# A fused attention and expert layer: value products move to the odd pairs, projections and turns to the even ones

### Which function is being tuned?

```python
xn = _layernorm(x)
qkv = xn @ qkv_w.T + qkv_b                  # split into q, k, v: 16 heads of 8
q, k = apply_rope(q, cos, sin), apply_rope(k, cos, sin)
scores = jnp.einsum('bhqd,bhkd->bhqk', q, k) / math.sqrt(Hd)
attn = jax.nn.softmax(jnp.where(causal, min, scores), axis=-1)
out = jnp.einsum('bhqk,bhkd->bhqd', attn, v)
attention = out.reshape(B, S, D) @ out_w.T + out_b
# experts: softmax gate on xn, top 2 of 8, shares normalised to 1
h = gelu(xf @ w1[e] + b1[e]);  y = h @ w2[e] + b2[e]
return x + attention + weighted_sum_of_the_two_chosen(y)
```

### Which lines change?

The value products move from behind pairs 0, 2, 4 to behind pairs 1, 3, 5. The Q, K, V and output projections and the turn of the attention result move from behind pairs 1 and 3 to behind pairs 0 and 2. The turn of a group's result (N) moves from behind pair 5 to behind pair 4, and VectorE's normalising of it with it. ScalarE's order follows: the bias copies of the projections one pair earlier, the copy of po behind the exponentials of pair 5 instead of pair 4. Two expert buffers in PSUM (y_ps) swap their order, and VectorE's first expert copies stay at pair 5.

```diff
--- before.py
+++ after.py
@@ -29,7 +29,7 @@
 NEG = -1e38
 SLOTS = 2
 ST_BANKS = 3
-N_AT = 5
+N_AT = 4
 PAIRS = 6
 
 CHUNKS = [[(0, 0, 512)], [(0, 1, 384)], [(0, 2, 256), (256, 3, 128)]]
@@ -106,9 +106,9 @@
                 out.append(("S", i, p))
             if p == N_AT and period > 1:
                 out.append(("N", i))
-            if p == 1 and i == 2 and n + 1 < NB:
+            if p == 0 and i == 2 and n + 1 < NB:
                 out.append("V")
-            if p == 3 and i == 3 and n > 0:
+            if p == 2 and i == 3 and n > 0:
                 out.append("OP")
             if n == 0 and i == 0 and p in XT_BESIDE:
                 out.append(("XT", POOL_NORM + XT_BESIDE.index(p)))
@@ -126,9 +126,9 @@
     for i in range(NI):
         for pair in range(PAIRS):
             out += [("T", i, pair, h) for h in range(2)]
-            if pair in (1, 3) and i < 2 and n + 2 < NB:
+            if pair in (0, 2) and i < 2 and n + 2 < NB:
                 out.append(("QK"[i], pair // 2))
-            if pair == 3 and i == 2 and n > 0:
+            if pair == 2 and i == 2 and n > 0:
                 out.append("AT")
     return out
 
@@ -255,7 +255,7 @@
         po = ctx.enter_context(nc.psum_tensor("po", [P, 512], F32))
 
         first = slot(("S", 0, 0), Batch(EXPERTS_AT))[0]
-        h_ps, y_ps, xT_ps = [st[:, k] for k in range(2)], [st[:, 2], wk[:, 1 - first, 0]], [po, wk[:, 1 - first, 1]]
+        h_ps, y_ps, xT_ps = [st[:, k] for k in range(2)], [wk[:, 1 - first, 0], st[:, 2]], [po, wk[:, 1 - first, 1]]
 
         xg_dram = nc.dram_tensor("xg_dram", (BLOCKS * P, D), F32, kind="Internal").ap()
         y_dram = nc.dram_tensor("y_dram", (RUN * P, D), F32, kind="Internal").ap()
@@ -752,19 +752,19 @@
                         act.wait_ge(lead_ready, 1)
                         nc.scalar.activation(lead[:, :], lead[:, :], ACT.Exp).then_inc(lead_exp_ready, 1)
                     exps(b, i, 0)
-                    exps(b, i, 1)
                     if i < 2 and most:
                         evac_qk(b.plus(2), i, halves=(0,))
+                    exps(b, i, 1)
                     exps(b, i, 2)
-                    exps(b, i, 3)
                     if i < 2 and most:
                         evac_qk(b.plus(2), i, halves=(1,))
                     if i == 2 and b.n > 0:
                         evac_at(b.plus(-1), b, None)
+                    exps(b, i, 3)
                     exps(b, i, 4)
+                    exps(b, i, 5)
                     if i > 0 or b.n > 0:
                         evac_o(b if i else b.plus(-1), (i - 1) % NI)
-                    exps(b, i, 5)
 
             def turn(k):
 
@@ -925,7 +925,7 @@
                 dve.wait_ge(wk_full[bank], n)
 
                 dve.wait_ge(out_bias_added, NB)
-                wait(dve, results_added, added_by(NI * (b.n + 1) + 3, 3) if key_b else 2 * NT)
+                wait(dve, results_added, added_by(NI * (b.n + 1) + 3, 2) if key_b else 2 * NT)
                 row = b.at(TJ * b.n, TJ)
                 t = acc[:, row:row + TJ, :] if isinstance(row, int) else acc[:, bass.ds(row, TJ), :]
                 nc.vector.tensor_tensor(t, wk[:, bank, 0, :].rearrange("p (j d) -> p j d", j=TJ), t,
@@ -1147,23 +1147,23 @@
                             maxima(period + AHEAD, b, i, pair, None, pair == 1)
                         if period + 1 == NI * EXPERTS_AT and pair in (3, 4):
                             read_expert(pair - 3)
-                        if period + 1 == NI * EXPERTS_AT and pair == N_AT:
+                        if period + 1 == NI * EXPERTS_AT and pair == PAIRS - 1:
                             first_w1()
                         if pair == N_AT and period > 1:
                             norm(b if i > 1 else b.plus(-1), ("N", i), b, (i - 2) % NI)
-                        if period + 1 == NI * EXPERTS_AT and pair == N_AT:
+                        if period + 1 == NI * EXPERTS_AT and pair == PAIRS - 1:
                             first_w2()
                         if pair == 1 and more:
                             dve.wait_ge(first_reduced, period + 2)
                         if pair == 1 and period + 1 < GROUPS:
                             max_rows(period + 1, ("S", i, 1), b)
-                        if pair == 1 and i == 2 and b.n + 1 < NB:
+                        if pair == 0 and i == 2 and b.n + 1 < NB:
                             put_v(b.plus(1), "V", b, None)
                         if period == 0 and pair in (3, 5):
                             split_qk(b1, pair // 4)
                         if pair == 2 and i in (2, 3) and b.n + 2 < NB:
                             split_qk(b.plus(2), i - 2)
-                        if pair == 3 and i == 3 and b.n > 0:
+                        if pair == 2 and i == 3 and b.n > 0:
                             add_out(b.plus(-1), b)
                         if b.n < 2:
                             route_beside(PAIRS * period + pair)
@@ -1401,15 +1401,15 @@
                         scores(g_q, b, i, pair, None, period + 1 if pair == 1 and period + 1 < GROUPS else None, period)
                         if pair == N_AT and (i > 1 or b.n > 0):
                             turn_o(b if i > 1 else b.plus(-1), ("N", i), b, (i - 2) % NI)
-                        if pair == 1 and i == 2 and b.n + 1 < NB:
+                        if pair == 0 and i == 2 and b.n + 1 < NB:
                             project_v(b.plus(1), "V", b)
-                        if pair % 2 == 0 and weighs:
+                        if pair % 2 == 1 and weighs:
                             weigh(prev, (i - 1) % NI, ((0,), (1,), (2, 3))[pair // 2])
-                        if pair in (1, 3) and i < 2 and b2.n < NB:
+                        if pair in (0, 2) and i < 2 and b2.n < NB:
                             project(b2, i, halves=(pair // 2,))
-                        if pair == 3 and i == 3 and b.n > 0:
+                        if pair == 2 and i == 3 and b.n > 0:
                             project_out(b.plus(-1), b)
-                        if pair == 3 and i == 2 and b.n > 0:
+                        if pair == 2 and i == 2 and b.n > 0:
                             turn_attn(b.plus(-1), b)
                         if period == 0 and pair in XT_BESIDE:
                             turn_x(POOL_NORM + XT_BESIDE.index(pair))
```

### Where does the old version spend its time?

How to read it: one execution, slowest core, us unless ns; L and a number is a source line. 1 busy time by engine, 2 the same in 40 slices (tenths; PEclk the granted TensorE clock), 3 DMA queues, 4 the chain that set the end, 5 groups by cost and what they waited for, 6 DMA issues and landing times.

```text
span 580.9 us, 13582 instructions
## 1 busy us (share of the span) xinstructions
PE 504.4 (87%) x4563; PEld 321.9 (55%) x4563; DVE 408.5 (70%) x814; ACT 327.7 (56%) x826; POOL 223.3 (38%) x237
## 2 busy tenths in 40 slices
PE   6967878798888899879999999999888988889886
PEld 4623334334434443469999999996444444444434
DVE  6966557788777867755656566665797898878833
ACT  1301554465665566556666666666755655665673
POOL 4499520058878878100000000000771583333350
PEclk8965798899999999979999999999999999999998
DMA  8260263221352254432222222220312423311121
GB/s 230 52 185 3 76 177 102 65 67 38 115 169 88 65 155 124 169 79 64 70 65 67 66 65 68 63 63 26 86 45 80 105 57 92 108 51 44 32 62 38
DMA packets 57987, 49.01 MB, mean 84 GB/s; under 512 B 8144, under 2 KB 47312, under 8 KB 57808
## 3 DMA queue, kind: packets, MB, share of 16 engines
q1 hardware_dynamic: 42768, 33.20, 20.7%
q0 software_dynamic: 4096, 8.40, 4.9%
q10 hardware_dynamic: 11072, 6.75, 4.2%
HBM read 17.44 MB, written 16.19 MB: 58 GB/s over the span
## 4 chain that ended last, share of the span: by engine, by line
PE 63%; DVE 20%; issue 6%; ACT 4%; SPq 2%; DMA 2%; ACTq 1%; DVEq 1%
PE st L1433 11%; PE po L1272 11%; PE st L1217 11%; DVE nm L884 9%; PE st L1238 7%; PE wk L1442 5%; PE st L1442 5%; PE wk L1255 4%; ACT probs L733 4%; PE st L1292 3%; DVE nm L882 3%; SPq L412 2%; PE wk L1242 1%; ACTq L412 1%; PE wk L1229 1%
## 5 line engine op out<-in xcount | busy, mean ns | idle before, releaser
L733 ACT ACTIVATE probs<-st 128x384 f32<-128x384 f32 (+1 forms) x384 | 181.0, 523 | 154.2 <-PE st L1238 143.5
L884 DVE TENSOR_REDUCE nm<-wk 128x2 f32<-128x1024 f32 (+2 forms) x161 | 170.6, 1062 | 51.1 <-PE wk L1255 45.5
L1217 PE MATMUL st<-stack 32*128 32x512 f32 (+3 forms) x512 | 93.0, 397 | 49.9 <-DVE nm L884 30.2
L1217 PEld LDWEIGHTS st<-stack 32*128 32x128 f32 x512 | 45.1, 185 | 137.0 <-ACT probs L733 86.6
L780 ACT ACTIVATE scratch<-st,scratch 128x128 f32<-128x128 f32 x284 | 81.2, 369 | 49.8 <-PE st L1433 49.8
L1229 PE MATMUL wk<-stack 32*128 32x512 f32 (+3 forms) x512 | 92.6, 399 | 8.5 <-ACTq L672 4.1
L566 POOL TENSOR_TENSOR scratch<-scratch,rope_sb 128x512 f32<-128x512 f32 x14 | 17.9, 1277 | 198.8 <-ACT scratch L665 192.0
L1272 PE MATMUL po<-probs,v_sb 128*9 128x512 f32 (+3 forms) x1024 | 87.6, 438 | 0.0
L631 POOL DMA_INDIRECT late<-y_dram,place x64 | 60.7, 949 | 67.6 <-DVE acc L1138 56.6
L1433 PE MATMUL st<-scratch 128*128 128x128 f32 x568 | 79.9, 285 | 4.2 <-ACT scratch L773 3.0
L1433 PEld LDWEIGHTS st<-scratch 128*128 128x128 f32 x568 | 70.5, 195 | 8.1 <-issue 3.5
(11 more groups left out here) (129 smaller groups left out, 623.7 us busy)
## 6 DMA issues: line engine op xcount, KB each, us to landing
stack<-halves SPq DMA_DIRECT2D x92, 128.0 KB
xg_dram<-late ACTq DMA_DIRECT2D x12, 384.0 KB, 4.8
late<-xg_dram SPq DMA_DIRECT2D x71, 64.0 KB, 1.8
y_dram<-scratch SPq DMA_DIRECT2D x71, 64.0 KB, 1.6
xn_room<-in_w_dram SPq DMA_DIRECT2D x1, 2064.0 KB, 8.8
acc<-in_x_dram SPq DMA_DIRECT2D x8, 256.0 KB, 5.6
w_sb<-in_w_dram SPq DMA_DIRECT2D x8, 256.0 KB
stack<-zeros SPq DMA_DIRECT2D x28, 64.0 KB
```

The lines of the kernel that those rows point to most:

```text
L733: nc.scalar.activation(probs[i % 2][:, 2 * gp + h, at:at + w], st[:, n % ST_BANKS, 0:w], ACT.Exp, scale=SCALE).then_inc(st_free, 1)
L884: nc.vector.tensor_reduce(dst, src, AX.X, ALU.max, negate=True).then_inc(wk_free[w], 1)
L1217: last = nc.tensor.matmul(st[:, (n + h) % ST_BANKS, col:col + width], k[r, i_k, kt * P:kt * P + P], q[r, i_k, kt * P:S], start=piece == 0, ...
```

### What were the times without the change?

| | |
|---|---|
| time of three runs | 580.74, 587.35, 590.98 us; median 587.35 us |
| profiled execution | 582.67 us, span 580.9 us |
| TensorE matmul busy (PE) | 504.4 us, 87% |
| VectorE busy (DVE) | 408.5 us, 70% |
| ScalarE busy (ACT) | 327.7 us, 56% |
| GpSimd busy (POOL) | 223.3 us, 38% |
| chain that ended last | PE 63%, DVE 20%, issue 6%, ACT 4% |
| mean granted TensorE clock | 0.952 of full speed |

### Did it help?

The kernel now needs 2.7% more time.

The changed kernel takes 600.76 us (median of 596.19 to 606.02) against 585.62 us for the kernel before: a ratio of 1.0272, with a 95% interval of 1.0214 to 1.0330. It is slower, by about 15 us. The profiled execution after took 598.25 us with a span of 596.4 us, 15.5 us more than the one before.

The account below looks back on a forecast made before the run. TensorE was taken to set the pace where the change acts. Gains of 2.0 + 1.2 + 1.2 + 1.2 = 5.6 us, against about 1 us at the end and about 1 us for unfilled pairs, net 3.6: 583.7 us, between 575 and 592.

Parts of the forecast that it names:

- the moves remove no work: Whole kernel: the change removes no work; in plain periods every pair keeps one piece of filler, only of the other parity.
- TensorE sets the pace where the change acts: Plain group periods: TensorE is busy 10.22 of 11.02 us, and the difference is waits for VectorE to empty a slot.
- V ahead of pair 1 and the output projection ahead of pair 3 wait less: First half: V periods gain about 0.5 us four times, output projection periods 0.4 us three times.
- 0.2 us for each of six periods: Second half: VectorE also adds expert results and its own chain binds, so only 0.2 us of gain per period, 1.2 in all.
- the same wait stands before pair 5: Plain periods: the 0.70 us wait before the next period's first scores moves before pair 5; 0.1 us gain in 12 periods.
- The forecast's sentence on the other side: Every period: pair 3's maxima come too late for N; 0.4 us in 30 periods, 599.4 us; slower by over 2% 0.07.
- routing work and GpSimd can be left out: Not a stated step: the prediction's sum has no term for routing work or GpSimd.
- about 1 us is exposed at the end: End of the kernel: po is copied after the last exponentials, a loss of about 1 us.
- The forecast's further 1 us: Last two batches: unfilled even pairs cost about 1 us.

### Why was the prediction wrong?

The forecast was 583.7 us, between 575 and 592, a little faster than before. Measured were 600.76 us against 585.62, a ratio of 1.0272 (1.0214 to 1.0330).

**The main cause** is the new place of N, the turn of a group's result: behind pair 4 of the six pairs of a period, in an order in which the other pieces moved too. The PSUM slot that N takes there is freed by VectorE's maxima of pair 3. VectorE reaches those late wherever the split of Q and K (a cast and a subtraction), the addition of the output projection or routing work is queued ahead of them. In the changed kernel N waited for maxima 15 times, 15.1 us in total; before it had waited once, 0.29 us. Against that, the waits of the pairs' scores for maxima fell from 30.2 to 18.4 us, so the price of N's place is not these 15.1 us; it is read from runs that differ in that place alone. In the 14 periods behind the experts, at a clock of 0.99 to 1.00, the changed kernel took 155.48 us, with N put back behind pair 5 149.27, and before the change 153.41: N's place cost 6.2 us there and turned a gain of 4.1 us into a loss of 2.1. With GpSimd's scatters delayed in both, it cost the same (155.60 us against 149.30). Moving N alone in the old kernel made the whole 1.46% slower (1.0146, 1.0066 to 1.0226). In batches 1 and 2 a second thing came in: the split slid into GpSimd's rotation of Q and K. With N put back and GpSimd's scatters delayed so that split and rotation don't meet, the ratio fell from 1.0272 to 1.0065; with N back alone it was 1.0197, with the scatters alone 1.0171. So these two together are about three quarters of the loss. The two single intervals overlap, and moving N alone also brought the split into the rotation, so how the loss divides between them is not settled.

Point by point:

- *That the moves remove no work* held: the count of matmuls is the same, and all other engines' busy times agree within 1.1 us. *That TensorE sets the pace where the change acts* is doubtful in batches 1 and 2, where a higher clock gave little back (below).
- *That V ahead of pair 1 and the output projection ahead of pair 3 wait less* held in part. The output projection's wait of 1.32 us behind the experts went. At the V projection there, waits of 0.45 and 0.42 us became one of 0.47; ahead of the experts, where the forecast had put about 0.5 us of gain, 0.60 us only fell to 0.54 (batch 3). With N put back, the 14 periods behind the experts gained 4.1 us; the forecast had kept 0.2 us for each of six periods there.
- *That with N behind pair 4 "the same wait stands before pair 5", at a gain of 0.1 us in each plain period, is the step that failed.* In a plain period the wait is where the forecast put it (0.58 us ahead of pair 5, instead of 0.71 us a pair later), yet the first such period behind the experts took 11.16 us instead of 11.01. With N put back it took 10.74, and with N moved alone in the old order 10.77: either part gains, and together they lose. In the other periods there are two waits. N first waits for pair 3's maxima (0.67 and 0.88 us in the V and output periods of one batch behind the experts), then pair 5 waits for pair 4's (0.50 us). The forecast saw that the split and the addition delay pair 3's maxima, but charged it as a smaller gain in the output periods only.
- *The forecast's sentence on the other side*, 0.4 us of new wait for N in each of 30 periods and 599.4 us, had this mechanism. That its time came near the measured one is luck: N waited in 15 periods, 1.0 us each, while the scores waited 11.8 us less, and two thirds of the loss lie in batches 1 and 2, where the overlap with GpSimd had its part.
- *That routing work and GpSimd can be left out* was not said, but the sum had no term for them, and that was wrong. Of the 15.5 us that the span grew, 10.5 lie in the eight periods of batches 1 and 2. In batch 1 the split had ended 0.26 us ahead of GpSimd's rotation. In the changed kernel VectorE was 3.7 us later there and GpSimd 0.8, so the cast and the subtraction took 1.33 and 1.64 us instead of 0.42 and 0.69, and N waited 2.27 us. The overlap alone, brought about in the old order by delaying scatters, cost little (1.0043, 1.0011 to 1.0076).
- *That about 1 us is exposed at the end* was too small, though by less than it seems. The stretch of the last two periods and the end took 28.8 us instead of 26.0. In all traces with the value products at the odd pairs this is 27.1 to 29.0 us, in those with them at the even pairs 25.2 to 26.0. Some of it goes with the clock: at 0.97 to 0.98 it is 27.06 us against 25.20 and 25.80, so 1.3 to 1.9 us. The forecast's further 1 us, for unfilled pairs in the last two batches, would lie partly here.

The Trainium skill's page "SBUF — State Buffer", section "Summary: rules for kernel authors", says that where a VectorE instruction has two SBUF inputs and the GpSimd instruction reads SBUF, the second to issue fully blocks until the first finishes. The trace of the changed kernel fits that roughly: the subtraction issued at 148.91 us, GpSimd's addition ran from 148.66 to 150.00 us, and the subtraction ended at 150.55 us.

The granted clock looked like the cause and wasn't the main one. Matmuls were busy 10.4 us longer, and the mean clock fell from 0.952 to 0.936. With idle transposes ahead of N in the five periods with the longest waits, the clock of batches 1 and 2 rose from 0.90 to 0.98. That stretch became 3.1 us shorter, of the 10.5 us that it had lost, but the kernel stayed at 1.0286 (1.0223 to 1.0349). Behind the transposes N still waited for maxima each time (0.42 to 2.39 us), so they did not hold it up. A likely reading, only argued, is that VectorE's chain sets the pace there, so that faster matmuls mostly wait longer for it. As a stretch of a single trace can differ by 2 to 3 us by chance, this bounds the clock's price only roughly.

About 0.65% stays when N's place and the overlap of split and rotation are both undone. The longer end (2.8 us) is the largest piece that the trace shows of it; 1.6 us stay in batches 1 and 2, where GpSimd's rotation still met another VectorE instruction (a minimum that took 1.91 us instead of 0.16, behind which TensorE waited 1.66 us). The rest was not isolated.

### What carries over to other kernels?

When work moves in a fixed order of PSUM slots, write down for each moved piece which earlier piece frees its slot and where the freeing engine stands in its own queue then; the piece that looked free (a turn of 0.6 us) can inherit the worst wait. A wait that appears at one instruction can be balanced by waits that go at others: compare the sums, and take the price from runs that differ in the one place. An engine that runs at its own pace beside the others, here GpSimd, makes alignment part of the schedule: look in the trace how far its work is from the neighbour's that it slows; a margin of 0.26 us was lost here when the neighbour moved by 3.7 us. Longer matmuls at a lower clock can be the effect of waits, and a run that restores the clock without removing the wait tells the two apart.

### What did the runs show of the hardware that was not expected?

- Waits of TensorE of 1.81, 2.27 and 1.89 us, inside a stretch in which it is otherwise busy, were followed by the lower of its two clock levels. In the changed kernel the granted clock was 1.00 up to 198.2 us. N then waited 1.89 us, and from 200.1 to 204.2 us the clock was 0.50, that is 1.2 instead of 2.4 GHz:

```profile
190.00:198.20 8.20, 7.47 (x74) 3.92 (x74) 6.46 (x10) 5.12 (x11) 7.19 (x7) 1.00 0.12 39
200.10:204.20 4.10, 4.03 (x32) 2.09 (x32) 2.46 (x5) 0.87 (x2) 3.19 (x4) 0.50 0.17 58
```

  N's four transposes took 1.09 us there instead of 0.60 to 0.63. In the kernel before, with the overlap added, waits of 1.45 and 1.29 us left the clock at 1.00. The length of a wait alone does not decide it: with N moved alone in the kernel before, a wait of 1.46 us was followed by a clock of 0.50 (N's transposes behind it took 1.08 us). The Trainium skill's page "TensorE: Matmul & The Clock Gate", section "What's actually happening", says that the throttled state is the default and that activity releases the throttle. The trace shows the two levels; no run here tests which is the default.
- One VectorE instruction can be held far longer than one GpSimd instruction. With N put back the cast took 3.38 us instead of 0.42, from 150.89 to 154.27 us, while GpSimd ended an indirect DMA (150.50 to 151.46 us) and then ran two multiplications of 1.28 and 1.25 us one after the other from 151.48 us on. With N moved alone in the kernel before, the subtraction took 3.35 us instead of 0.69, from 145.12 to 148.47 us, across two such multiplications (145.42 to 147.91 us). It had issued ahead of both, while an indirect DMA of GpSimd's ran to 145.40 us. By the Trainium skill's rule cited above it would at most have waited for that one; the measurement differs, and it decides, though GpSimd's times in the profile are rough.
